# Two causal attention stages under a new planner: second batch's projections among the maxima, banks given out singly, products in two pieces, turns later and split by GpSimd

## The chip, the cores and the metric

The kernel runs on one core of one Trainium2 chip, as one program. Its time is device time in microseconds; several runs are taken, and their median counts. One more run was profiled, and every row below is from that one execution. TensorE is called PE (its weight loads PEld), VectorE DVE, ScalarE ACT, GpSimd POOL, and SyncE SP.

## The reference, cut to what matters

The program computes nine layers on x of 2 batches x 1024 positions x 128: pooled attention, expert network, causal self-attention ("ab"), expert network, linear attention, routed network, causal self-attention ("cb"), routed network; each adds to x. Only the two causal attentions are changed. They have 16 heads of 8 dimensions:

```python
qkv = x @ w_qkv + b_qkv                       # x is layer-normed
scores = einsum('bqhd,bkhd->bhqk', q, k) * HEAD_DIM ** -0.5
# ab: heads 0-3 causal; heads 4-15 only the last 33 keys. cb: all heads causal
w = softmax(where(mask, -inf, scores))
out = einsum('bhqk,bkhd->bqhd', w, v) @ w_out + b_out
```

## The kernel before

One function, `causal_attention`, makes both stages ("ab" with `windowed`, "cb" without). A batch's 1024 queries are two halves of 512 (`c`), and the 16 heads are four groups of 4 (`gr`): 16 chunks a stage. The order is batch 0 with c = 0 then 1, batch 1 with c = 1 then 0, four groups each. In ab three of the four groups are windowed; in the order `[1, 2, 0, 3]` the third is the full one.

Each of the four half-batches `hx` goes through the front: layer-norm on DVE, `xt` (four PE transposes, one ACT copy), `proj` (queries and keys in fp32), `sub` twice (PE takes the rounded bf16 part away, ACT keeps the next part; L1222), and `v` (values, kept by DVE; L1310). SP stores the parts to scratch (L964) and loads them back stacked per group (`stack`, L974), so that one bf16 matmul holds all cross products of the parts: stores and stacks in the order store 0, four stacks of half 0, store 1, four stacks of half 1, stores 2 and 3, the stacks of batch 1.

Then, per chunk: maxima (`max` or `win` units; PE writes masked scores for two heads to a pair of banks, DVE reduces them, L1273 and L1277), 4 windowed units, 8 units for c = 0 and 16 for c = 1. A `turn` closes the chunk: DVE merges the two key halves if c = 1 (L1268), PE transposes the maxima (L1099), and DVE makes three bf16 parts of their negatives with four operations (L1284 to L1290). GpSimd, one chunk after the other, stores them to scratch (L1001), waits, loads them into three more rows of the stacked queries (L1006) and waits before the next. So scores come out of PE with their maxima already subtracted; `score` waits on `max_stacked` for its chunk. ACT takes the exponentials, two banks a step, into fp32 probability buffers `pts` (L1257). `mix` multiplies them with the values on PE, four heads side by side in 32 columns each, adding up in bank 7; ACT keeps the output (L1245), and `den`, `tat`, `out` divide, turn, project and add it to x (L1294, L1296, L1237, L1302).

PE's, ACT's and DVE's orders are written out ahead by one loop in Python, a planner with costs in ns (L806 to L911). The front stands whole ahead of everything in a fixed list (L802). Maxima, turns and late work share two slots of two banks, `2 * (slot % SLOTS)`, in turn; score steps take banks 4, 5, 6 in rotation; there are 6 probability buffers, four of them in the storage of `xn` and `xt`. The turn's transpose stands right behind the chunk's last maximum.

Of the kernel before, what the change touches and what calls it, by code (L numbers as in the profile page):

```python
# [17 lines left out]
P = 128  # L18
# [26 lines left out]
PTS = 6  # L45
SLOTS, E_BANKS, O_BANKS = 2, (4, 5, 6), (7,)
RING = 6
N_TABLES = 31
# [678 lines left out]

def causal_attention(nc, g, name, wqk, wv, wo, col_bq, col_bk, bc_v, bc_o, windowed, scratch, scratch_max):
# [5 lines left out]
    with ExitStack() as ctx:  # L734
# [5 lines left out]
        pt_own = t("pt", [P, PTS - 4, 2 * BANK])  # L740

        pts = ([pt_own[:, j, :] for j in range(PTS - 4)] + [g.xn[:, 8 * j:8 * j + 8, :].rearrange("p t d -> p (t d)") for j in range(2)]
               + [g.xt[:, 2 * BANK * j:2 * BANK * j + 2 * BANK] for j in range(2)])
# [5 lines left out]
        nr, np3 = t("nr", [GH * 4, P]), t("np3", [GH * 4, 2, 3, P], BF16)  # L749
# [18 lines left out]
        def max_units(k):  # L768
            gi, b, gr, c = chunks[k]
            if is_win(gr):  # L770
                return [("win", k, i) for i in range(4 * c, 4 * c + 4)] + [("turn", k)]
            return [("max", k, pair, q, kc) for pair in range(GH // 2) for q in range(4 * c, 4 * c + 4)
                    for kc in range(c + 1)] + [("turn", k)]
# [7 lines left out]
        def max_cost(u):  # L781
            if u[0] == "turn":
                return 900
            if u[0] == "win":
                return 150 + 4 * (P + WINDOW) * 1.04
            return 150 + 2 * min(BANK, P * (u[3] + 1) - BANK * u[4]) * 1.04

        def exp_cost(st):
            if st[0] == "win":
                return 1000  # L790
            c = chunks[st[1]][3]
            return 200 + 2 * (BANK - max(0, P * st[2] - BANK * c)) * 0.83

        def finish(b, tiles):
            out = []
            for k in range(len(tiles) + 2):
                for kind, lag in (("den", 0), ("tat", 1), ("out", 2)):
                    if 0 <= k - lag < len(tiles):
                        out.append((kind, b, tiles[k - lag]))
            return out  # L800

        front = [("xt", 0), ("proj", 0), ("xt", 1), ("sub", 0, 0), ("sub", 0, 1), ("proj", 1), ("v", 0), ("sub", 1, 0), ("sub", 1, 1),  # L802
                 ("xt", 2), ("v", 1), ("proj", 2), ("xt", 3), ("sub", 2, 0), ("sub", 2, 1), ("proj", 3), ("v", 2), ("sub", 3, 0),
                 ("sub", 3, 1), ("v", 3)]
        schedule = [(ev[0], ev) for ev in front]
        units = [u for k in range(len(chunks)) for u in max_units(k)]  # L806
        steps = [st for k in range(len(chunks)) for st in exp_steps(k)]
        last_step, job_of, out_of = {}, {}, {}
        njob, nout, nstep = 0, 0, 0
        pe_at, pe_tiled, dve_at, act_at = 0, True, 0, 0  # L810
        slot_at, bank_at = [0] * SLOTS, [0] * len(E_BANKS)
        turned_at, chunk_end, unit_end, kept_at = {}, {}, {}, 0
        nslot, ndone = 0, 0
        pvs, late, exp_end = [], [], []
        TURN_NS, LATENCY, SWITCH = 7500, 260, 110
        while units or steps or pvs or late:
            options = []
            if units:
                gi = chunks[units[0][1]][0]
                ready = max(slot_at[nslot % SLOTS], dve_at if units[0][0] == "turn" else 0)  # L820
# [50 lines left out]
            elif what == "exp":  # L871
# [16 lines left out]
                if st[0] == "win" or st[3] == 1:  # L888
# [3 lines left out]
                    if last_of_chunk:  # L892
                        nout += 1
# [927 lines left out]
```

## Time and profile before

| what | value |
|---|---|
| median of 3 runs | 1239.3 us (1239.18 to 1240.32) |
| the profiled execution's own time | 1239.71 us |
| its span, first to last instruction | 1238.0 us |
| mean granted PE clock | 0.937 |
| PE busy over the span | 1048.0 us (85%) |
| DVE busy | 765.5 us (62%) |
| ACT busy | 618.2 us (50%) |
| POOL busy | 134.7 us (11%) |
| stage ab, from its last norm statistics to the next stage | about 151 to 351 us |
| stage cb, likewise | about 688 to 1004 us |

The busy shares are means over nine stages with different limits. A matmul's end is modelled, so a busy PE isn't one at its peak. Times of rows are microseconds from the start of the span.

### The profile page before, as it was taken

Reading aid. Unit: us, or ns where it says so; the run is one execution under the profiler, and the core shown is the slowest. Engines: PE = TensorE matmul, PEld = TensorE weight load, DVE = VectorE, ACT = ScalarE, POOL = GpSimd, SP = SyncE. Lnnn points to the kernel's source line nnn. Section 1 sums busy time; section 2 is a strip of 40 time slices with the busy share of each in tenths; the row PEclk is TensorE's granted clock in tenths of the full one; section 3 lists DMA queues with packets and bytes.
Section 4 is the critical chain, followed back from the end, with each engine's and each line's share of the span. In section 5 each row is a group of like instructions: output and inputs, shape, how many; then the busy total and the mean of one; then the engine's idle time right before and its main releaser. Section 6 shows DMA issues by size and latency. Waiting matters only on the chain. (4 is left out here: it accounts for less than half of the span.)

```text
span 1238.0 us, 24959 instructions
## 1 busy us (share of the span) xinstructions
PE 1048.0 (85%) x9222; PEld 743.0 (60%) x9226; DVE 765.5 (62%) x2447; ACT 618.2 (50%) x1200; POOL 134.7 (11%) x213
## 2 busy tenths in 40 slices
PE   4797777889969659999999568888898769999996
PEld 2475734545648348999999333223233249999996
DVE  6895427987353566555555468899985145666552
ACT  2454352466634325554543336577776634555441
POOL 3243312112001000000000111110111000000000
PEclk9898987999989779999999769899999969999998
DMA  4104055200040200000000370010000000000001
GB/s 99 27 2 141 1 180 181 56 5 6 4 141 1 69 1 1 2 1 1 1 2 1 104 248 10 3 54 3 3 4 4 1 1 1 1 2 1 1 1 35
DMA packets 51501, 43.25 MB, mean 35 GB/s; under 512 B 6155, under 2 KB 48632, under 8 KB 51384
## 3 DMA queue, kind: packets, MB, share of 16 engines
q1 hardware_dynamic: 48312, 40.86, 11.2%
q8 instruction: 77, 1.26, 0.4%
q0 software_dynamic: 3072, 0.80, 0.3%
q14 instruction: 40, 0.33, 0.1%
HBM read 26.18 MB, written 14.02 MB: 32 GB/s over the span
## 5 line engine op out<-in xcount | busy, mean ns | idle before, releaser
L1713 DVE SCALAR_TENSOR_TENSOR r_z<-ps,r_comb,r_z 128x128 f32<-128x128 f32 x512 | 159.4, 341 | 170.3 <-issue 136.9
L1488 PEld LDWEIGHTS ps<-e_w,r_ht 128*128 128x128 f32 x2048 | 247.7, 192 | 10.9
L1488 PE MATMUL ps<-e_w,r_ht 128*128 128x128 f32 x2048 | 248.5, 275 | 0.0
L1571 ACT ACTIVATE r_ht<-ps 128x1024 f32<-128x1024 f32 x128 | 129.7, 1023 | 178.5 <-PE ps L1488 176.6
L1488 PE MATMUL ps<-r_xs,e_w 128*128 128x512 f32 x768 | 212.2, 412 | 0.0
L1273 DVE TENSOR_REDUCE cb_mx<-ps 128x2 f32<-128x1024 f32 (+1 forms) x192 | 173.4, 951 | 17.8 <-PE ps L1011 15.6
L1488 PEld LDWEIGHTS ps<-r_xs,e_w 128*128 128x128 f32 x768 | 137.5, 192 | 23.4
L1011 PE MATMUL ps<-ks,qs 61*128 61x512 bf16 (+4 forms) x672 | 97.9, 315 | 8.8 <-DVE cb_mx L1273 7.0
L1257 ACT ACTIVATE xt<-ps 128x512 f32<-128x512 f32 (+4 forms) x192 | 81.7, 477 | 46.3 <-PE ps L1011 44.4
L1257 ACT ACTIVATE xn<-ps 128x512 f32<-128x512 f32 (+4 forms) x192 | 82.4, 482 | 43.0 <-PE ps L1011 41.2
L1011 PE MATMUL ps<-qs,ks 64*128 64x128 bf16 (+4 forms) x840 | 95.9, 275 | 5.9 <-ACT xt L1257 2.2
L1257 ACT ACTIVATE cb_pt<-ps 128x512 f32<-128x512 f32 (+3 forms) x128 | 56.4, 493 | 41.8 <-PE ps L1011 40.2
L1731 POOL TENSOR_TENSOR x<-x,r_z 128x512 f32<-128x512 f32 x8 | 10.2, 1272 | 547.5 <-DVE r_z L1713 547.5
L1011 PEld LDWEIGHTS ps<-mask_k,eye 64*128 64x128 bf16 x640 | 20.3, 95 | 63.8 <-ACT xt L1257 20.5
L1011 PE MATMUL ps<-mask_k,eye 64*128 64x64 bf16 (+1 forms) x640 | 41.4, 208 | 18.5 <-ACT xt L1257 7.7
L1011 PEld LDWEIGHTS ps<-qs,ks 64*128 64x128 bf16 x840 | 38.4, 95 | 30.9 <-ACT xt L1257 9.3
L1011 PEld LDWEIGHTS ps<-ks,qs 61*128 61x128 bf16 x672 | 34.9, 100 | 31.6 <-DVE cb_mx L1273 20.3
L1011 PE MATMUL ps<-mask_q,eye 64*128 64x64 bf16 (+1 forms) x640 | 43.2, 217 | 10.7 <-DVE cb_mx L1273 7.6
L1011 PEld LDWEIGHTS ps<-mask_q,eye 64*128 64x128 bf16 x640 | 24.1, 98 | 45.0 <-DVE cb_mx L1273 24.2
L1273 DVE TENSOR_REDUCE ab_mx<-ps 128x2 f32<-128x1024 f32 (+3 forms) x48 | 43.4, 951 | 5.7 <-PE ps L1011 5.4
L1011 PE MATMUL ps<-xn,va 128*32 128x128 f32 (+4 forms) x560 | 42.9, 397 | 0.6 <-ACT ab_mixed L1245 0.2
L1011 PE MATMUL ps<-xt,va 128*32 128x128 f32 (+4 forms) x552 | 41.5, 390 | 1.5 <-ACT xt L1257 1.1
(320 smaller groups left out, 1603.0 us busy)
## 6 DMA issues: line engine op xcount, KB each, us to landing
f_w<-in_L_ffn_w SPq DMA_DIRECT2D x16, 512.0 KB, 7.6
qs<-scratch SPq DMA_DIRECT2D x64, 96.0 KB, 2.4
ks<-scratch SPq DMA_DIRECT2D x64, 96.0 KB, 2.4
scratch<-ab_mixed SPq DMA_DIRECT2D x8, 384.0 KB, 3.2
scratch<-cb_mixed SPq DMA_DIRECT2D x8, 384.0 KB, 3.1
scratch<-ab_mixed SPq DMA_DIRECT2D x8, 256.0 KB, 3.5
scratch<-cb_mixed SPq DMA_DIRECT2D x8, 256.0 KB, 3.6
x<-n_L_attn_a_hidden_states SPq DMA_DIRECT2D x4, 256.0 KB, 3.8
```

The costliest lines, as they stand in the source:

```text
L1011: mm = lambda o, l, r, a=True, z=True, **k: pe.matmul(o, l, r, start=a, stop=z, **k)
L1257: act.activation(pts[n % PTS][:, BANK * odd + lo:BANK * odd + hi], ps[:, banks[odd], lo:hi], ACT.Exp).then_inc(exped, 1)
L1273: dve.tensor_reduce(mx[:, k % 2, kc, 2 * pair:2 * pair + 2, q % 4], ps[:, bank:bank + 2, 0:n], AX.X, ALU.max).then_inc(a_used, 1)
L1488: mm = lambda o, l, r, a=True, z=True: pe.matmul(o, l, r, start=a, stop=z)
L1571: act.activation(ht[:, k % HBUF, :, :], ps[:, 2 * (k % 2):2 * (k % 2) + 2, :], ACT.Silu).then_inc(h_ready, 1)
L1713: dve.scalar_tensor_tensor(z[:, ti, :], ps[:, 4 + k % 2, P * i:P * i + P], comb[:, n % 2, i, e // EG, e % EG:e % EG + 1], z[:, ti, :], ALU ...
L1731: pool.tensor_tensor(xc, xc, z[:, 4 * c:4 * c + 4, :], ALU.add).then_inc(closed, 1)
```

## The change

A class `Plan` takes the place of the planner loop. It places the front's steps too, in competition with the rest, keeps a time for every one of the eight banks and every probability buffer, and models SP's stores and stacks. Maxima of c = 1 split a query tile's keys in two equal halves (`max_keys`) and no longer into 512 and the rest. A turn's transpose is placed after at least one unit of the next chunk. DVE makes one operation of a turn (the negative into `top`); GpSimd makes the three parts with five operations ahead of its store, and DVE, two chunks on, waits for the fifth of them (`max_step`) and no longer for the store. Products of 384 or 512 columns are made in two pieces. There are seven probability buffers, with `xn` and `xt` halves alternating, so that those of batch 0 can be used while batch 1's front isn't done. Once no maxima are left, scores may also use banks 0, 1, 2, and outputs bank 3. The core of the diff:

```diff
-PTS = 6
-SLOTS, E_BANKS, O_BANKS = 2, (4, 5, 6), (7,)
+PTS_OWN = 3
+PTS = PTS_OWN + 4
 RING = 6
+Q_ORDER = (0, 1, 2, 3)
...
+def max_keys(q, kc):
+
+    n = P * (q + 1) // (q // 4 + 1)
+    return n * kc, n * kc + n
...
+class Plan:
+    HOP, MATMUL_END, OP_END, SWITCH = 110, 165, 90, 90
+    STORE, LOAD, LAND = 660, 450, 2400
+    SPLIT = 384
+    FOR_MAX, FOR_EXP, FOR_LATE, FOR_PV, WINDOW = -1000, -550, -400, (-2500, -2000, -300, 3500, 3500, 3500, 3500, 3500), 100
+    TURN = 8200
...
+    def on_pe(self, ready, tiled, cost):
+        start = max(self.pe + (self.SWITCH if tiled != self.tiled else 0), ready)
+        self.tiled, self.pe = tiled, start + cost
+        return start + cost + self.MATMUL_END + self.HOP
...
+    def choose(self):
+        self.transfer()
+        options = []
+        only_exps = not self.units
+        pairs = ((0, 1), (2, 3)) if self.turned_at or self.n_front < 5 * NC else ((0, 1), (2, 3), (4, 5))
+        single = (3, 2, 1, 0)
+        exp_banks = (4, 5, 6) if not only_exps else (4, 5, 6, 2, 1, 0)
+        out_banks = (7,) if not only_exps else (7, 3)
+        if not self.turned_at:
+            single = (6, 7, 5, 4, 3, 2)
+            pairs = ((0, 1), (2, 3))
+        done = self.front_at
+        for hx in range(NC):
+            for what, need in ((("xt", hx), ()), (("proj", hx), (("xt", hx),)), (("sub", hx, 0), (("proj", hx),)),
+                               (("sub", hx, 1), (("sub", hx, 0),)), (("v", hx), (("xt", hx),))):
+                before = (what[0], hx - 1) + what[2:]
+                if what in done or any(n not in done for n in need) or (hx and before not in done):
+                    continue
+                if what[0] == "xt":
+                    ready = max(self.free(single)[0], 3400 + 1150 * (hx + 1))
+                elif what[0] == "proj":
+                    two = sorted((self.bank_at[b], b) for b in single)[:2]
+                    ready = max(two[1][0], done["xt", hx])
+                elif what[0] == "v":
+                    ready = max(self.free(single)[0], done["xt", hx])
+                else:
+                    ready = self.part_at[hx, what[2]][0]
+                urgent = -3000 + 100 * hx if hx < 2 else -1000 + 100 * hx
+                if what[0] == "v":
+                    urgent += 900
+                options.append((ready, self.pe + urgent, what))
+        if self.units:
+            u = self.units[0]
+            gi, b, gr, c = self.chunks[u[1]]
+            at = self.stacks(gi, c)
+            if u[0] == "turn":
+                self.close_chunk(u)
+                self.units.pop(0)
+                return
+            if at is not None:
+                ready, pair = min((max(self.bank_at[i] for i in p), p) for p in pairs)
+                options.append((max(ready, at), self.dve + self.FOR_MAX, ("unit", u, pair)))
+        if self.pending:
+            u, ready, behind = self.pending[0]
+            if self.n_a > behind or not self.units or self.n_a >= behind and self.units and self.stacks(self.chunks[self.units[0][1]][0], 1) is None:
+                at, bank = self.free(single[:4])
+                options.append((max(at, ready), self.pe - 2000, ("turn", u, bank)))
+        if self.late:
+            at, bank = self.free(single[:4])
+            options.append((max(at, self.late[0][0]), self.dve + self.FOR_LATE, ("late", bank)))
+        if self.steps and self.steps[0][1] in self.turned_at:
+            two = sorted((self.bank_at[b], b) for b in exp_banks)[:2]
+            usable = range(PTS) if self.n_front == 5 * NC else range(PTS - 2 if ("v", 1) in done else PTS_OWN)
+            at, pt = min((self.pt_at[j], j) for j in usable)
+            if at < 1e12:
+                options.append((max(self.turned_at[self.steps[0][1]], two[1][0], at - 400), self.act + self.FOR_EXP, ("exp", [two[0][1], two[1][1]], pt)))
+        if self.jobs and (self.n_front == 5 * NC or ("v", 1) in done and self.chunks[self.jobs[0][1][1][1]][1] == 0):
+            ready, ev, *_ = self.jobs[0]
+            if ev[2]:
+                at, bank = self.free(out_banks)
+                ready = max(ready, at)
+            waiting = self.waiting_steps
+            spare = sum(at < 1e12 for at in self.pt_at)
+            options.append((ready, self.pe + self.FOR_PV[min(spare, 7)], ("pv",)))
+        start = max(self.pe, min(o[0] for o in options))
+        ready, _, what = min((o for o in options if o[0] <= start + self.WINDOW), key=lambda o: o[1])
+        self.place(ready, what)
...
+    def close_chunk(self, u):
+        k = u[1]
+        ready = self.dve
+        if self.chunks[k][3] == 1 and not self.is_win(self.chunks[k][2]):
+            self.events.append(("merge", k, self.n_a))
+            self.merge_count[k] = 1 + max(self.merge_count.values(), default=0)
+            ready = self.on_dve(0, 32)
+        self.pending.append((u, ready + self.OP_END + self.HOP, self.n_a))
...
+                each, ready, r = BANK / 0.6, [ready, ready], 0
+            else:
+                banks, r = self.banks_of[hx], what[2] + 1
+                self.events.append((kind, hx, what[2], banks))
+                each, ready = BANK / 2.4, self.part_at[hx, r - 1]
+            full = [self.on_pe(at, False, each) for at in ready]
+            ends = [self.on_act(at, BANK) for at in full]
+            self.part_at[hx, r] = [at + self.HOP for at in ends]
...
+            pieces = ((BANK - each, BANK),) if st[0] == "win" or each < self.SPLIT else ((BANK - each, BANK - each // 2), (BANK - each // 2, BANK))
+            for j, piece in enumerate(pieces):
+                self.jobs.append((end + self.HOP, (self.n_job, st, pos == 0 and j == 0, n), j == len(pieces) - 1, last, piece))
+                self.n_job += 1
...
+        top, nr, np3 = t("top", [GH * 4, 2, P]), t("nr", [GH * 4, P]), t("np3", [GH * 4, 2, 3, P], BF16)
...
-                pool.wait_ge(max_step, 3 * k + 3)
+                pool.wait_ge(a_used, use_of["turn", k] + 1)
                 if k:
                     pool.wait_ge(max_stacked, 32 * k)
+                pool.tensor_copy(np3[:, k % 2, 0, :], top[:, k % 2, :]).then_inc(max_step, 1)
+                pool.wait_ge(max_step, 5 * k + 1)
+                pool.tensor_tensor(nr[:, :], top[:, k % 2, :], np3[:, k % 2, 0, :], ALU.subtract).then_inc(max_step, 1)
+                pool.wait_ge(max_step, 5 * k + 2)
+                pool.tensor_copy(np3[:, k % 2, 1, :], nr[:, :]).then_inc(max_step, 1)
+                pool.wait_ge(max_step, 5 * k + 3)
+                pool.tensor_tensor(nr[:, :], nr[:, :], np3[:, k % 2, 1, :], ALU.subtract).then_inc(max_step, 1)
+                pool.wait_ge(max_step, 5 * k + 4)
+                pool.tensor_copy(np3[:, k % 2, 2, :], nr[:, :]).then_inc(max_step, 1)
+                pool.wait_ge(max_step, 5 * k + 5)
                 pool.dma_start(scratch_max[k].rearrange("r p q -> p r q"), np3[:, k % 2, :, :]).then_inc(max_stored, 16)
                 pool.wait_ge(max_stored, 16 * k + 16)
...
-                    pe.wait_ge(a_used, u)
-                    if merges[k]:
-                        pe.wait_ge(mx_merged, merges[k])
+                    pe.wait_ge(a_used, last_use[k] + 1)
+                    if k in plan.merge_count:
+                        pe.wait_ge(mx_merged, plan.merge_count[k])
...
+                    n, st, banks, _, pt, read = rest
+                    if read:
+                        act.wait_ge(pv_done, read)
+                    elif pt >= PTS_OWN:
+                        act.wait_ge(norm.turned, 2 * ((pt - PTS_OWN) // 2) + 2)
+                        act.wait_ge(proj, 4 * ((pt - PTS_OWN) // 2) + 4)
+                        act.wait_ge(v_full, 2 * ((pt - PTS_OWN) // 2) + 2)
...
-                        dve.wait_ge(max_stored, 16 * (k - 1))
-                    top = ps[0:GH * 4, bank, 0:P]
-                    dve.tensor_scalar(np3[:, k % 2, 0, :], top, -1.0, None, ALU.mult).then_inc(max_step, 1)
-                    dve.wait_ge(max_step, 3 * k + 1)
-                    dve.scalar_tensor_tensor(nr[:, :], top, -1.0, np3[:, k % 2, 0, :], ALU.mult, ALU.subtract).then_inc(a_used, 1)
-                    dve.wait_ge(a_used, u + 1)
-                    dve.tensor_copy(np3[:, k % 2, 1, :], nr[:, :]).then_inc(max_step, 1)
-                    dve.wait_ge(max_step, 3 * k + 2)
-                    dve.tensor_tensor(np3[:, k % 2, 2, :], nr[:, :], np3[:, k % 2, 1, :], ALU.subtract).then_inc(max_step, 1)
+                        dve.wait_ge(max_step, 5 * (k - 1))
+                    dve.tensor_scalar(top[:, k % 2, :], ps[0:GH * 4, bank, 0:P], -1.0, None, ALU.mult).then_inc(a_used, 1)
...
+                elif kind == "merge":
+                    k, used = rest
+                    dve.wait_ge(a_used, used)
+                    dve.tensor_tensor(mx[:, k % 2, 0, :, :], mx[:, k % 2, 0, :, :], mx[:, k % 2, 1, :, :], ALU.max).then_inc(mx_merged, 1)
```

## Rows read from the trace of the kernel before

**Rows 1.** Stage cb: us; PE, PEld, DVE, ACT, POOL busy; clock, DMA, GB/s.

```profile
710.00:721.30 11.30, 7.95 (x32) 4.43 (x31) 0.69 (x1) 8.69 (x14) 0.00 (x0) 0.92 0.73 236
721.30:737.50 16.20, 8.98 (x99) 3.79 (x98) 14.02 (x21) 0.00 (x0) 1.68 (x3) 0.61 0.85 278
...
775.00:907.00 132.00, 112.25 (x1241) 38.55 (x1237) 118.33 (x156) 91.53 (x200) 11.85 (x22) 0.97 0.05 15
907.00:951.50 44.50, 41.09 (x481) 16.60 (x477) 33.17 (x71) 31.48 (x73) 6.15 (x12) 1.00 0.02 4
951.50:994.00 42.50, 30.91 (x390) 12.73 (x386) 5.53 (x26) 28.30 (x79) 1.65 (x3) 1.00 0.01 2
```

**Rows 2.** The same view, stage ab.

```profile
184.70:199.00 14.30, 9.35 (x97) 4.59 (x96) 12.06 (x22) 0.00 (x0) 1.85 (x3) 0.62 0.90 299
199.00:241.00 42.00, 37.67 (x775) 24.76 (x775) 33.52 (x56) 23.36 (x61) 8.35 (x16) 0.94 0.21 58
```

**Rows 3.** Order of time at the start of cb, and its loads' landing.

```profile
693.58 3.78 PE L1011 MATMUL ps<-xt,c_wqk 128*128 128x512 f32 x4 [0.68 <-ACT xt L1229]
...
701.23 1.98 PE L1011 MATMUL ps<-xt,c_wqk 128*128 128x512 f32 x4 [0.78 <-ACT cb_mixed L1222]
...
703.79 0.91 SPq L974 DMA_DIRECT2D ks<-scratch  x2
...
721.35 0.34 PE L1011 MATMUL ps<-mask_q,eye 64*128 64x128 bf16 x4
...
qs<-scratch SPq DMA_DIRECT2D x64, 96.0 KB, 2.4
```

**Rows 4.** DVE by line in cb (last: ab): busy us, mean ns, idle before.

```profile
L1273 DVE TENSOR_REDUCE cb_mx<-ps 128x2 f32<-128x1024 f32 (+1 forms) x192 | 173.4, 951 | 17.8 <-PE ps L1011 15.6
L1290 DVE TENSOR_TENSOR cb_np<-cb_nr,cb_np 16x128 bf16<-16x128 f32 x16 | 4.5, 280 | 0.5
L1284 DVE TENSOR_SCALAR cb_np<-ps 16x128 bf16<-16x128 f32 x16 | 4.5, 279 | 7.0 <-PE ps L1099 7.0
L1286 DVE SCALAR_TENSOR_TENSOR cb_nr<-ps,cb_np 16x128 f32<-16x128 f32 x16 | 4.5, 278 | 0.6
L1288 DVE CAST cb_np<-cb_nr 16x128 bf16<-16x128 f32 x16 | 3.4, 214 | 0.5
...
L1277 DVE TENSOR_REDUCE ab_mx<-ps 128x4 f32<-128x640 f32 (+1 forms) x48 | 37.2, 801 | 8.8 <-PE ps L1011 8.0
```

**Rows 5.** PE by line in cb.

```profile
L1099 PE MATMUL ps<-ident,cb_mx 128*16 128x128 f32 x16 | 4.5, 283 | 6.4 <-DVE cb_mx L1273 3.3 <-DVE cb_mx L1268 2.7 <-DVE cb_an L1296 0.2
```

**Rows 6.** Order of time on GpSimd (POOL), stage ab.

```profile
207.96 0.53 POOL L1001 DMA_DIRECT2D scratch_max<-ab_np  x1 [3.57 <-DMA qs<-scratch_max]
...
213.21 0.53 POOL L1001 DMA_DIRECT2D scratch_max<-ab_np  x1 [2.18 <-DMA qs<-scratch_max]
```

**Rows 7.** GpSimd's other operations: by line, and in order of time.

```profile
L723 POOL TENSOR_TENSOR x<-x,f_o 128x256 f32<-128x256 f32 x16 | 11.6, 725 | 89.8 <-ACT f_o L672 89.8
L1731 POOL TENSOR_TENSOR x<-x,r_z 128x512 f32<-128x512 f32 x8 | 10.2, 1272 | 547.5 <-DVE r_z L1713 547.5
...
115.84 0.29 POOL L81 TENSOR_SCALAR_AFFINE_SELECT eye<-eye 128x128 bf16<-128x128 bf16 x1
116.27 0.29 POOL L81 TENSOR_SCALAR_AFFINE_SELECT mask_q<-mask_q 128x128 bf16<-128x128 bf16 x1
```

**Rows 8.** Order of time on PE in cb's middle, around two products.

```profile
865.42 0.64 PE L1011 MATMUL ps<-xn,va 128*32 128x256 f32 x8
...
865.99 0.26 PE L1011 MATMUL ps<-mask_k,eye 64*128 64x128 bf16 x4
...
870.57 0.39 PE L1011 MATMUL ps<-ks,qs 61*128 61x512 bf16 x2 [0.71 <-DVE cb_mx L1273]
...
870.89 1.06 PE L1011 MATMUL ps<-cb_pt,va 128*32 128x512 f32 x8
...
871.89 0.26 PE L1011 MATMUL ps<-mask_q,eye 64*128 64x128 bf16 x4
```

More of the change, by code:

```diff
@@ L771, in max_units @@
                 return [("win", k, i) for i in range(4 * c, 4 * c + 4)] + [("turn", k)]
-            return [("max", k, pair, q, kc) for pair in range(GH // 2) for q in range(4 * c, 4 * c + 4)
+            return [("max", k, pair, q, kc) for pair in range(GH // 2) for q in (Q_ORDER if c == 0 else range(4, 8))
                     for kc in range(c + 1)] + [("turn", k)]
@@ L794, in finish @@
[L794 to L814, printed above, removed]
@@ L941, in causal_attention @@
-        merges, n_merged = {}, 0
-        for k, (gi, b, gr, c) in enumerate(chunks):
-            n_merged += c == 1 and not is_win(gr)
-            merges[k] = n_merged if c == 1 and not is_win(gr) else 0
+        plan = Plan(chunks, is_win, max_units, exp_steps)
+        use_of, out_of, last_step = plan.use_of, plan.out_of, plan.last_step
         dens = {}
-        for _, kind, *rest in numbered:
+        last_use = [use_of[max_units(k)[-2]] for k in range(len(chunks))]
+        for kind, *rest in plan.events:
@@ L1210, in _, with keep_part @@
                         mixing = True
-                    mix(*rest)
+                    if chunks[st[1]][1] == 1 and before:
+                        pe.wait_ge(v_ready, NC)
+                    banks_free(before)
+                    mix(st, bank, n, used, piece)
         @block.scalar
         def _(act):
-            def keep_part(slot, hx, r):
+            def keep_part(hx, r, banks):
                 b, half = divmod(hx, 2)
@@ L1261, in _, with take @@
             norm.vector(dve)
-            def take(slot, u, unit):
-                kind, bank = unit[0], bank_of(slot)
-                if kind == "turn" and merges[unit[1]]:
-                    k = unit[1]
-                    dve.wait_ge(a_used, u)
-                    dve.tensor_tensor(mx[:, k % 2, 0, :, :], mx[:, k % 2, 0, :, :], mx[:, k % 2, 1, :, :], ALU.max).then_inc(mx_merged, 1)
+            def take(u, unit, banks):
+                kind, bank = unit[0], banks[0]
                 dve.wait_ge(a_full, u + 1)
```

495 lines of the change are left out of this document (278 added, 217 removed).

## The prediction

> **What bounds the kernel now.** I read the windows of the two causal attention stages first. The change touches nothing else: the banded stage "ab" runs from 151 to 351 us, the full one "cb" from 688 to 1004, and the other 722 us stand. Each stage has a head in which PE and ACT make the projections, a middle in which DVE takes maxima while PE and ACT work on scores, exponentials and products of earlier chunks, and a tail in which the maxima are over. The reader is to see three things [rows 1, 2]. In cb's middle (775 to 907) DVE is busy 118 of 132 us, PE 112 and ACT 92: DVE is nearest to its limit and PE second (85%). In ab's middle PE is the limit: 37.7 of 42 us from 199 on (90%), with DVE at 80%. In the tail of cb no engine is full: PE 30.9 and ACT 28.3 of 42.5 us; they wait for one another over three score banks.
>
> Then I read the order of time at the start of cb. The first group's four loads have been issued by about 704.3 (the last two in 0.91 us from 703.79), and such a load lands 2.4 us after issue, so the first group's queries and keys are there at about 706.7. The first maximum runs at 721.35 [rows 3]: 14.6 us later, because all four half-batches' projections stand ahead of it on PE. Stage ab has the same front, event for event, and its first maximum at 184.7 [rows 2]. In the next stretch, 721.3 to 737.5, only maxima run: PE is busy 9.0 of 16.2 us at a granted clock of 0.61, mostly its lower level [rows 1].
>
> Last the groups by line on DVE and PE, for what a turn costs [rows 4, 5], and GpSimd's own order of time, for its chain of transfers [rows 6].
>
> **The change part by part.**
>
> *Projections of batch 1 among the maxima.* The same 8 transposes, 4 projection matmuls, 8 subtractions and 8 value matmuls per stage move; the order of SP's transfers is unchanged. What starts earlier is the first maximum, at best by the 14.6 us. I take less, as the planner's constants, followed, delay the first half-batch: transposes 0 and 1, projection 0, and then PE is free at 7.83 us of its own clock while the first subtraction is ready at 7.95, just outside its window of 0.1; so projection 1 goes first. One projection took 3.78 us at the low clock and about 2 warm [rows 3], so the first store, and with it the first load, comes 2 to 4 us later. First maximum at 710 in cb: 11 us gained, bounds 9 and 14. The same in ab: 11. What is left of batch 1's front then lies in the stretch where only maxima run, where PE has 7 idle us in cb and 5 in ab [rows 1, 2]. With six banks instead of two slots most of it will be done in PE's waits before 710. I add 1 us in cb (0 to 4) and, as ab's PE is full later, 2 in ab (0 to 5). Without that cover the two half-batches would cost their PE time, of which the 8.0 us busy between 710 and 721.3 [rows 1] are the greater part.
>
> *Turns later, and split by GpSimd.* DVE loses L1286, L1288 and L1290: 4.5 + 3.4 + 4.5 us and 1.6 of gaps in cb, 14.0 for 16 turns. DVE also idles 7.0 us ahead of L1284, and PE 6.4 ahead of the turn's transpose L1099, because that transpose stands right behind the last maximum; a turn issued one unit later takes most of this away. Together (14.0 + 7.0) / 16 = 1.3 us per turn [rows 4, 5]. It counts where DVE sets the pace: about 10 turns between 737.5 and 907, so 13 us in cb at most, and nothing if PE becomes the limit at once. I take 7. From 907 to 951.5 PE is 92% busy [rows 1] and I take nothing. In ab, where PE is the limit, PE's own wait is what returns: 4 (0 to 8).
>
> *The price of the split.* GpSimd now makes five dependent operations of 16x128 ahead of each store. No row has them. Its two-input operation takes 1272 ns at 512 elements and 725 at 256, so 450 at 128; one-input ones of 128 lie near the select's 290 [rows 7]. The step of that select's chain, 0.43 us, holds 0.14 of waiting. Sum: 2 x 0.45 + 3 x 0.30 + 5 x 0.14 = 2.5 us, bounds 2.2 (five at 0.29) and 3.0 (five at 0.45). Where a chunk has 16 maxima of 0.95 us [rows 4] this is only latency, hidden by the chunk of exponentials in hand. But GpSimd's loop is serial: split, store, wait, two loads, wait, next. Its cycle is 5.25 us now [rows 6] and becomes 7.75. In ab's windowed chunks the maxima take DVE only four times 0.80 us [rows 4], in cb's four opening ones about 6 in all, and TURN (8.2 us) knows nothing of a queue on GpSimd. Behind the scores that wait on `max_stacked` stand the next maxima on PE, and DVE itself waits on `max_step` when it is two chunks ahead. PE has 37.7 us of work for the six or so chunks between 199 and 241 [rows 2], 6.3 for each, so about 1 us of each chunk's lag shows. I take 5 in ab and 2 in cb; bounds 0 and 12, 0 and 10. The Trainium skill speaks against this part (GPSIMD Engine Reference, When to use GPSIMD: elementwise work belongs on VectorE, GpSimd is about twice as slow on two inputs); by that rule moving the split there pays only while its lag is covered, and no run here shows that yet.
>
> *Products in two pieces.* 64 more pieces in cb and 16 in ab (steps with 384 or 512 columns in the one unwindowed group of ab, in all groups of cb), each again 8 PE instructions. A product of 512 columns runs from 870.89 to the next PE start at 871.89, 1.00 us; one of 256 from 865.42 to 865.99, 0.57. Two halves cost 2 x 0.57 - 1.00 = 0.14 more. Going into a product costs about 0.1: a pair of 512-column maxima, 0.21 us at 2.4 GHz, holds PE from 870.57 to 870.89 when a product follows [rows 8]. So a piece costs from nothing (halves that follow on one another) to 0.25 us (set apart by scores): in cb's middle 48 pieces, 0 to 12 us of PE. With PE at 112 of 132 that fits, and it is why I took 7 and not 13 above. In ab: 0 to 4 us; I take 1. The Trainium skill's TensorEngine Tiling (Array Packing), Tiling Modes, says that changing the tiling mode drains the engine. The 0.1 us on the way into a product agrees; by it every piece set apart pays twice, and the sum would sit at the 0.25 end.
>
> *Even halves for the maxima, a seventh probability buffer, banks singly.* The columns that DVE reduces are the same, so I cost the even split at nothing: DVE's 173.4 us stay [rows 4]. The buffers and banks matter in the tail, where scores may use six banks and outputs two: 42.5 us go toward PE's 30.9 plus its fills. I take 5 (0 to 10).
>
> **Sum.** cb: -11 + 1 + 2 - 7 - 5 = -20. ab: -11 + 2 + 5 + 1 - 4 = -7. Together -27 on the profiled execution's 1239.7, so 1213. The median of the runs, 1239.3, differs by less than a measurement can tell; 0.2% (2.5 us) is about what can be told from no change.
>
> **The rivals.**
>
> *Everything feeds* (0.17). GpSimd's lag stays covered (7 us fewer) and DVE's relief comes out whole (13 and 8 instead of 7 and 4): 10 more. 1213 - 17 = 1196. For it: DVE's 90% in cb's middle. Against: PE at 90% in ab.
>
> *PE is the limit after all* (0.17). The relief is worth nothing (11 given back), and cb's 48 middle pieces cost up to 0.25 each, of which about 8 us show. 1213 + 19 = 1232. For it: PE's second place everywhere, and the drains. Against: PE's busy time holds pipeline ends, so there is more room than 85% says.
>
> *GpSimd's chain sets the pace* (0.13), on the other side. Place: the 20 short chunks (12 windowed in ab, 8 with c = 0 in cb). If each adds its 2.5 us to PE's queue, that is 50 instead of 7: 1213 + 43 = 1256. It makes the kernel slower from the point where 34 us show, about 14 of the 20. For it: GpSimd in ab already waits only on its own loads from chunk to chunk (5.25 us), and the plan does not know it. Against: PE's 6 to 7 us a chunk, and two chunks of slack on DVE.
>
> *That the change does not do what it says*, the front staying whole ahead of the maxima, would still give most of the start, as six banks let ACT drain it faster; that lies within the first case.
>
> **How the numbers follow.** The likeliest, with 0.53, is the sum, 1213; its terms' bounds, not all at once, give 1198 to 1228. Eight in ten: 1190 takes in most of the first rival, 1238 most of the second; the third stays out. Faster by over 0.2% (below 1236.8): 0.53 + 0.17 + 0.12 of the second's 0.17 = 0.82. Within: 0.04. Slower: 0.13 + 0.01 = 0.14.
>
> **What would show it.** The first maximum in cb near 710. One DVE operation of 16x128 per turn instead of four, and GpSimd's cycle near 7.8 us in ab's short chunks. In cb's middle c = 1 chunks some 1 us shorter and PE above 90%. PE's wait for the loads `qs<-scratch_max` at some 5 to 15 us in the two stages. In the tail ACT above 75%. Wrong: long waits of PE for those loads or for GpSimd's pieces (third rival), or cb's middle as long as before with PE full (second).

## The result and the profile after

The changed kernel takes 1183.3 us (median of 4 runs, 1182.57 to 1187.22) against 1239.2 for the kernel before on the same chip: a ratio of 0.9558, 95% interval 0.9532 to 0.9584. That is 56 us where 27 were forecast, and below the range (1190 to 1238): the direction was right, the size wrong by a factor of two.

I read both traces by the same marks: a stage's length from one step of its norm statistics to the first step of the next stage's, and inside it the 16 transposes of the turns. Stage ab fell from 198.1 to 182.1 us, cb from 314.8 to 277.2; the rest moved by 2.9. The windows of cb below go from the fifth turn (the first with c = 1) to the twelfth, from there to the sixteenth, and from there, the tail, to the stage's end. Columns: stretch, its length, then busy time and number of instructions of PE, PEld, DVE, ACT and POOL, granted clock, DMA share and GB/s. Before:

```profile
773.10:904.80 131.70, 112.16 (x1234) 38.53 (x1234) 118.05 (x154) 91.45 (x200) 11.56 (x21) 0.97 0.05 15
904.80:949.80 45.00, 41.50 (x498) 16.97 (x494) 33.83 (x72) 31.22 (x72) 6.61 (x12) 1.00 0.02 4
949.80:1004.40 54.60, 39.32 (x430) 18.19 (x430) 11.48 (x55) 31.36 (x88) 1.65 (x3) 0.92 0.01 2
```

After, with the stretch up to the first maximum ahead of them:

```profile
670.90:694.20 23.30, 19.85 (x79) 10.61 (x80) 7.65 (x28) 15.32 (x26) 4.94 (x4) 0.82 0.39 126
742.80:857.70 114.90, 106.38 (x1461) 44.80 (x1461) 110.83 (x133) 85.71 (x189) 23.58 (x56) 1.00 0.06 17
857.70:887.30 29.60, 28.91 (x455) 13.41 (x451) 25.26 (x36) 23.37 (x50) 13.47 (x32) 1.00 0.03 6
887.30:948.10 60.80, 55.12 (x725) 27.58 (x721) 15.87 (x75) 45.19 (x126) 3.37 (x8) 1.00 0.01 2
```

From the fifth turn to the end 231.3 us became 205.3. PE is busy there for nearly as long (193.0 and 190.4 us, at a granted clock of 0.92 to 1.00 before and 1.00 after), but that is 93% of the time where it was 83%. DVE stood idle 13.7 of the 131.7 us of the seven c = 1 chunks, and stands idle 4.1 of 114.9. The tail got longer, since the maxima end earlier and leave more exponentials behind: 126 ACT instructions where there were 88. The first maximum comes 23.3 us into cb, 32.5 before.

The groups of DVE and PE that answer to [rows 4, 5] (busy time, mean ns, idle time ahead):

```profile
L1451 DVE TENSOR_REDUCE cb_mx<-ps 128x2 f32<-128x256 f32 (+2 forms) x192 | 172.7, 952 | 11.2 <-PE ps L1174 9.7
L1461 DVE TENSOR_SCALAR cb_top<-ps 16x128 f32<-16x128 f32 x16 | 4.4, 275 | 2.6 <-PE ps L1264 2.5
L1264 PE MATMUL ps<-ident,cb_mx 128*16 128x128 f32 x16 | 4.6, 288 | 3.0 <-DVE cb_mx L1451 3.0
```

One DVE operation a turn is left of four. GpSimd's split, in a short chunk of ab, in order of time (start, length):

```profile
216.82 0.28 POOL L1154 CAST ab_np<-ab_top 16x128 bf16<-16x128 f32 x1 [1.41 <-DMA qs<-scratch_max]
217.18 0.42 POOL L1156 TENSOR_TENSOR ab_nr<-ab_top,ab_np 16x128 f32<-16x128 f32 x1
...
219.08 0.56 POOL L1164 DMA_DIRECT2D scratch_max<-ab_np  x1 [0.29 <-POOL ab_np L1162]
221.08 1.13 POOL L1169 DMA_DIRECT2D qs<-scratch_max  x2 [1.44 <-DMA scratch_max<-ab_np]
223.69 0.28 POOL L1154 CAST ab_np<-ab_top 16x128 bf16<-16x128 f32 x1 [1.48 <-DMA qs<-scratch_max]
```

The split takes 2.3 us and the cycle 6.9 (216.82 to 223.69), where it was 5.25 [rows 6]; 2.5 and 7.75 were forecast.

### The profile page after: what moved, and what is told of

The parts are those of the page before. It is cut to its first block and busy times, and to the rows that moved or that the text cites. A ratio compares the mean times of both kernels' runs of the same rounds, so it can differ in the third digit from the quotient of the medians.

```text
span 1181.5 us, 26604 instructions
## 1 busy us (share of the span) xinstructions
PE 1036.3 (88%) x9866; PEld 757.2 (64%) x9866; DVE 741.4 (63%) x2351; ACT 614.9 (52%) x1200; POOL 189.6 (16%) x373
## 5 line engine op out<-in xcount | busy, mean ns | idle before, releaser
L1664 PEld LDWEIGHTS ps<-e_w,r_ht 128*128 128x128 f32 x2048 | 247.7, 192 | 10.9
L1451 DVE TENSOR_REDUCE cb_mx<-ps 128x2 f32<-128x256 f32 (+2 forms) x192 | 172.7, 952 | 11.2 <-PE ps L1174 9.7
L1438 ACT ACTIVATE cb_pt<-ps 128x512 f32<-128x512 f32 (+2 forms) x192 | 85.4, 503 | 46.7 <-PE ps L1174 46.0
L1174 PE MATMUL ps<-ks,qs 61*128 61x160 bf16 (+6 forms) x672 | 98.7, 311 | 1.8 <-DVE cb_mx L1451 1.2
L1174 PE MATMUL ps<-cb_pt,va 128*32 128x256 f32 (+2 forms) x644 | 90.5, 371 | 0.0
L1438 ACT ACTIVATE xn<-ps 128x512 f32<-128x512 f32 (+4 forms) x148 | 66.5, 506 | 23.2 <-PE ps L1174 22.3
L1438 ACT ACTIVATE xt<-ps 128x512 f32<-128x512 f32 (+4 forms) x148 | 59.4, 457 | 22.3 <-PE ps L1174 21.0
L1174 PE MATMUL ps<-xn,va 128*32 128x256 f32 (+3 forms) x616 | 66.7, 334 | 0.5
L1174 PE MATMUL ps<-xt,va 128*32 128x256 f32 (+3 forms) x604 | 60.4, 314 | 0.2
L1438 ACT ACTIVATE ab_pt<-ps 128x320 f32<-128x320 f32 (+4 forms) x88 | 36.2, 464 | 34.7 <-PE ps L1174 34.4
L1174 PEld LDWEIGHTS ps<-ks,qs 61*128 61x128 bf16 x672 | 37.1, 98 | 21.6 <-DVE cb_mx L1451 8.0
L1455 DVE TENSOR_REDUCE ab_mx<-ps 128x4 f32<-128x640 f32 (+1 forms) x48 | 37.8, 807 | 15.3 <-PE ps L1174 15.0
```

Of the source, the lines that this page charges most:

```text
L1174: mm = lambda o, l, r, a=True, z=True, **k: pe.matmul(o, l, r, start=a, stop=z, **k)
L1438: act.activation(pts[pt][:, BANK * odd + lo:BANK * odd + hi], ps[:, banks[odd], lo:hi], ACT.Exp).then_inc(exped, 1)
L1451: dve.tensor_reduce(mx[:, k % 2, kc, 2 * pair:2 * pair + 2, q % 4], ps[:, bank:bank + 2, 0:n], AX.X, ALU.max).then_inc(a_used, 1)
L1455: dve.tensor_reduce(mx[:, k % 2, 0, :, i % 4].rearrange("p (h o) -> p o h", o=2), ps[:, bank:bank + 2, 0:2 * n].rearrange("p o (h k) -> p ...
L1664: mm = lambda o, l, r, a=True, z=True: pe.matmul(o, l, r, start=a, stop=z)
```

## The experiments

All runs in one table: the median of four to ten executions, and, from each profiled execution, the lengths in us. "c = 1 chunk" is a seventh of the time from cb's fifth to its twelfth turn, "last four" from its twelfth to its sixteenth. The kernel before, run again beside each group of experiments, took 1239.2 to 1241.1, so 2 us between two kernels are not told from nothing. The profiled execution of e4 took 1210.7 us, 5.7 above that kernel's median, at a granted clock of 0.85 in ab's tail: its length of ab is that execution's and not typical.

| kernel | time | ab | cb | c = 1 chunk | last four | tail of cb |
|---|---|---|---|---|---|---|
| before | 1239.2 | 198.1 | 314.8 | 18.8 | 45.0 | 54.6 |
| after | 1183.3 | 182.1 | 277.2 | 16.4 | 29.7 | 60.8 |
| e1 three parts by DVE | 1186.4 | 177.1 | 282.7 | 16.9 | 32.1 | 60.4 |
| e2 turn at once | 1235.6 | 198.0 | 309.2 | 18.5 | 36.1 | 68.4 |
| e3 products whole | 1193.4 | 181.8 | 284.3 | 17.5 | 33.6 | 55.4 |
| e4 two slots | 1204.9 | 200.0 | 282.7 | 16.2 | 29.9 | 68.5 |
| e5 no tail banks | 1202.9 | 185.3 | 290.2 | 16.4 | 29.3 | 74.3 |
| e6 front first | 1184.6 | 185.2 | 275.3 | 16.4 | 29.3 | 59.1 |
| e7 keys 512 and rest | 1187.0 | 185.2 | 278.8 | 17.4 | 30.8 | 53.3 |
| e8 turn in line | 1191.4 | 186.9 | 277.6 | 17.5 | 32.4 | 51.0 |
| e9 all old rules | 1221.5 | 192.7 | 305.3 | 19.0 | 34.5 | 63.3 |
| e11 two slots, no tail banks | 1220.1 | 192.6 | 301.5 | 16.4 | 29.9 | 85.2 |
| e12 split by stage | 1178.9 | 177.1 | 276.8 | 16.4 | 29.6 | 60.4 |
| e13 and second half held | 1174.3 | 173.5 | 274.0 | 16.4 | 29.6 | 60.4 |
| e14 new banks, else old rules | 1201.3 | 182.6 | 290.6 | 18.9 | 35.9 | 46.8 |
| e15 before, split by GpSimd | 1244.1 | 204.4 | 314.2 | 18.4 | 45.0 | 56.1 |
| e10 before, even keys | 1236.7 | 199.0 | 314.6 | 18.7 | 42.4 | 55.0 |
| e16 front first, four banks | 1196.0 | 191.0 | 283.6 | 16.4 | 29.7 | 60.8 |

A kernel with another rule gets another order from the planner, so a few us of each difference can be the order's; e1, e12 and e15 keep the order event for event. The seventh probability buffer was taken away only together with other rules, so its own share isn't shown. The two theories at the start: DVE's relief came out whole, or the two slots of two banks had been the hidden limit.

**One part undone at a time.**

The parts made by DVE (waits and counts left out of these lines):

```diff
-                    dve.tensor_scalar(top[:, k % 2, :], ps[0:GH * 4, bank, 0:P], -1.0, None, ALU.mult)
+                    dve.tensor_scalar(np3[:, k % 2, 0, :], top, -1.0, None, ALU.mult)
+                    dve.scalar_tensor_tensor(nr[:, :], top, -1.0, np3[:, k % 2, 0, :], ALU.mult, ALU.subtract)
+                    dve.tensor_copy(np3[:, k % 2, 1, :], nr[:, :])
+                    dve.tensor_tensor(np3[:, k % 2, 2, :], nr[:, :], np3[:, k % 2, 1, :], ALU.subtract)
```

> The kernel after with one thing undone: DVE makes the three parts again with four operations per turn, GpSimd only moves them; the orders of all engines stay as they are, event for event. Theory 'relief whole' (the 30 us that the prediction lacks are mostly DVE's time, as DVE is busy 90.3 of 94 us from 756 to 850): 14 us of DVE come back in cb, all but those of the four last chunks shown, some 10, and in ab 4; less what GpSimd's shorter cycle gives back: 1193 to 1199. Theory 'banks' (the two slots of two banks held maxima, turns and late work up, and their end gave the 30 us): at most 1188. By the terms of the prediction the relief by the split and the lag of GpSimd's chain cancel: 1183.

The time is 3.1 us longer, but the two stages together only 0.5, cb 5.5 longer and ab 5.0 shorter; the rest lies in stages that the edit doesn't touch. "Relief whole" falls as the main cause. The shape is that of the prediction: relief where DVE is the limit, lag where chunks are short.

The turn forced onto PE right behind the last maximum:

```diff
-            if self.n_a > behind or not self.units or self.n_a >= behind and ...
-                at, bank = self.free(single[:4])
-                options.append((max(at, ready), self.pe - 2000, ("turn", u, bank)))
+            at, bank = self.free(single[:4])
+            options = [(max(at, ready), self.pe - 9000, ("turn", u, bank))]
+            self.place(max(at, ready), options[0][2])
+            return
```

> The kernel after, but the planner places a chunk's turn right behind the chunk's last maximum, as before. Theory 'relief whole': PE waits again for the last maximum (its idle time there 3.0 us in cb after, 6.4 before) and DVE for the transpose (2.6 after, 7.0 before), about 8 us over the two stages and more where DVE is the limit: 1189 to 1194, and the scores start no earlier. Theory 'banks': the turn in a bank of its own costs little wherever it stands: 1183 to 1187.

Both expectations missed: 52 us. PE itself stands idle 45.4 us ahead of the 32 transposes of turns, 11.3 before:

```profile
L1265 PE MATMUL ps<-ident,cb_mx 128*16 128x128 f32 x16 | 4.7, 295 | 25.8 <-DVE cb_mx L1487 14.4 <-DVE cb_mx L1452 11.5
L1265 PE MATMUL ps<-ident,ab_mx 128*16 128x128 f32 x16 | 4.5, 281 | 19.6 <-DVE ab_mx L1456 12.2 <-DVE ab_mx L1487 4.2 <-DVE ab_mx L1452 3.2
```

This undid more than the change had done, as the kernel before lets scores and products stand between. So the milder form, in which only maxima may not pass (the 56 us in what was expected of it count the wait of the weight loads as well):

```diff
-            if self.n_a > behind or not self.units or self.n_a >= behind and ...
+            if True:
...
-        if self.units:
+        if self.units and not self.pending:
```

> The kernel after, but no maximum overtakes a turn: the turn's transpose is the next thing on PE after its chunk's last maximum among what DVE works on, while scores, products and late work may stand between, as before. Theory 'turn later' (its place made the shorter c = 1 chunks, 18.5 us each where PE stood still for every turn, 16.4 after): half or more of these 2 us a chunk come back, and DVE's idle time ahead of turns goes from 2.6 to 7 us or more: 1195 to 1215. Theory 'standstill' (that run lost its 50 us by PE's 56 us of idle time ahead of turns alone): 1184 to 1190, as predicted for this part (7.0 of DVE and 3.4 of PE in cb).

8.1 us: a c = 1 chunk is 1.1 us longer, but cb as a whole only 0.4, since the tail is 9.8 shorter; ab loses 4.8. The time lies between the two ranges, nearer to "standstill"; of "turn later" the chunks held (half of the 2 us came back), but DVE's idle time ahead of cb's turns rose only from 2.6 to 5.0. So e2's 52 us say nothing of the change.

Products and keys:

```diff
-    SPLIT = 384
+    SPLIT = 10000
```

> The kernel after with every product in one piece. If a piece costs what the prediction took (0 to 0.25 us, 80 more pieces) and PE is the limit, PE gets up to 11 us back: 1174 to 1182. If the pieces give PE shorter blocks between which maxima can stand, so that DVE is fed in time, one piece makes DVE wait: 1186 to 1193. If they are worth nothing either way: 1182 to 1185.

```diff
-    n = P * (q + 1) // (q // 4 + 1)
-    return n * kc, n * kc + n
+    return BANK * kc, min(BANK * kc + BANK, P * (q + 1))
```

> The kernel after, with the keys of a maximum split into 512 and the rest again, in kernel and planner alike. The prediction: the columns are the same, nothing: 1182 to 1185. Rival: a unit of 128 columns holds DVE about 0.35 us, less than PE needs to deliver the next one behind a product, so DVE starves behind short units, in each of the 32 pairs of units of c = 1 with a rest of 128 or 256: some 0.5 us a chunk and more, 1188 to 1195.

Whole products cost 10.0 us; uneven keys 3.7, which hardly stands out of the spread (1185.6 to 1189.6 against 1182.6 to 1187.2). In both a c = 1 chunk is 1.0 us longer, of which a shorter tail gives 5.4 and 7.5 us back, and DVE's idle time ahead of cb's maxima, 11.2 us after, rises to:

```profile
L1451 DVE TENSOR_REDUCE cb_mx<-ps 128x2 f32<-128x256 f32 (+2 forms) x192 | 174.0, 954 | 23.2 <-PE ps L1174 22.2
```

with whole products, and with uneven keys to:

```profile
L1450 DVE TENSOR_REDUCE cb_mx<-ps 128x2 f32<-128x1024 f32 (+1 forms) x192 | 173.9, 954 | 18.2 <-PE ps L1173 16.9
```

(A unit of 128 columns held DVE 0.42 us, where 0.35 had been taken.) So the pieces do cost PE something (from cb's fifth turn on it is busy 185.5 us with whole products, 190.4 with 469 instructions more, 59 pieces at 0.08 on average), but DVE waits less, and that is worth more.

The front:

```diff
-            if at is not None:
+            if at is not None and self.n_front == 5 * NC:
```

> The kernel after, with no maximum before all 20 steps of the front are placed. By the prediction's first term the projections of batch 1 among the maxima bring the first maximum 11 us forward in each stage: 1205 (that is +22). By the trace after, only the last values and the last subtractions still lie behind the first maximum there, and the six banks do it: the first maximum comes 1 to 3 us later in each stage, and the end at most as much: 1183 to 1189.

Within 1.3 us of after. The projections of batch 1 among the maxima, the first item of the change, are worth nothing that these runs show.

**The banks.** Two slots in rotation for maxima, turns and late work; no banks beyond 4 to 6 for scores and 7 for outputs; and both:

```diff
+    def slot(self):
+        pair = ((0, 1), (2, 3))[self.n_slot % 2]
+        return max(self.bank_at[b] for b in pair), pair
...
-                ready, pair = min((max(self.bank_at[i] for i in p), p) for p in pairs)
+                ready, pair = self.slot()
...
```

> The kernel after, but maxima, turns and late work take the two pairs (0,1) and (2,3) in strict rotation, one user a pair, as before; all else of the new planner stays. Theory 'banks': most of the missing 30 us comes back, the c = 0 chunks of batch 1 in cb take 40 to 45 us again (31.4 after) and each c = 1 chunk about 1 us more: 1200 to 1213. Theory 'relief whole', or that the order itself (when late work and products are placed) made the gain: at most 1189, with the c = 0 chunks at 32 to 35 us.

```diff
-        exp_banks = (4, 5, 6) if not only_exps else (4, 5, 6, 2, 1, 0)
-        out_banks = (7,) if not only_exps else (7, 3)
+        exp_banks = (4, 5, 6)
+        out_banks = (7,)
...
```

> The kernel after, with scores held to banks 4, 5, 6 and outputs to bank 7 to the end, as before. The prediction gave the tail's banks 5 us in cb (0 to 10) and nothing in ab: 1188. Theory 'order': what gives is when things are placed, the banks nothing: 1182 to 1185. Theory 'tail': the two-slot run lost 18 us in ab and 5 in cb, nearly all behind the last maximum, where scores stood on the slots' banks; if scores keep off them, late work in ab is not pushed back, and ab ends earlier than after: 1176 to 1182.

> The kernel after with the two slots in rotation for maxima, turns and late work, and without the banks of the tail: to be read against the run without tail banks, 1202.9. If slots of two banks hold up maxima or late work by themselves: 1210 or more. If banks singly are worth nothing in the middle and the slots hurt only where scores stand on their banks in the tail: 1199 to 1206.

21.6, 19.6 and 36.8 us. The last surprised me twice: the slots cost 17 us on top of the missing tail banks, and none of it lies in the middle, where a c = 1 chunk takes 16.4 us with either. All of it lies behind the last turns. ab's tail is 45.9 us after, 48.4 without tail banks, 57.2 with the slots as well, each at a granted clock of 1.00; cb's is 60.8, 74.3 and 85.2. So the slots did not hold up maxima (that half of "banks" falls, though e4's time lies in its range). In ab they leave more for the tail: 781 PE instructions there, where after and without tail banks have 714. In cb, what PE's weight loads wait for in the tail, after (engine, line, what for: sum, times, longest):

```profile
PEld ps L1174 <- ACT cb_pt L1438: 4.3, 14, 0.5
PEld ps L1174 <- ACT xt L1438: 2.6, 6, 0.6
...
PEld ps L1174 <- ACT xn L1438: 1.6, 5, 0.4
```

and without tail banks:

```profile
PEld ps L1174 <- ACT cb_pt L1438: 14.4, 25, 1.3
PEld ps L1174 <- ACT xt L1438: 4.7, 11, 0.8
PEld ps L1174 <- ACT xn L1438: 4.2, 11, 0.7
```

and with the slots as well (e11):

```profile
PEld ps L1181 <- ACT cb_pt L1445: 13.4, 23, 1.3
...
PEld ps L1181 <- ACT xt L1445: 4.0, 9, 0.8
PEld ps L1181 <- ACT xn L1445: 3.9, 10, 0.7
```

Without tail banks these loads wait 23.3 us for ACT, in place of 8.5: the scores wait for banks that ACT hasn't emptied. The slots add nothing to that (21.3). The 10.9 us by which they lengthen cb's tail are PE's own time: 71.6 us busy for 749 instructions, where without tail banks alone it is 60.2 for 731, at a granted clock of 0.78 and 0.95. The four executions of e11 fit this: three took 1219.6 to 1221.6 us at a mean clock of 0.928 to 0.930, and one 1211.1 at 0.939. So some 8 of the slots' 17 us seem to stand apart from the clock, most of them in ab, and the rest goes with it; why the clock falls further with the slots, these runs don't show.

**All old rules, and the banks alone.**

> The new planner with all the old rules together: three parts by DVE, no maximum past a turn, products whole, keys 512 and the rest, six buffers, two slots in rotation, no tail banks, no maximum ahead of the front's end. What stays new is the front on six banks and the planner's own choice of order. Single undoing cost 3.1, 8.1, 10.0, 3.7 and 19.6 us, together 44.5. Theory 'each counts' (the rules take different shares): 1223 to 1235, and what remains to the kernel before is the 18 us of the earlier start. Theory 'one cover' (PE and DVE are both nearly full, so that losses hide behind one another): 1205 to 1215.

> The old rules under the new planner as before, except that the banks are new: given singly, with the tail's banks. Theory 'banks': they alone make the 37 us, and the other rules only show when taken away one by one: 1183 to 1190. Theory 'only together' (a shorter middle moves work into the tail, and only the tail's banks let that work run quickly; without the shorter middle there is less for them to do): 1198 to 1212.

Both leave the new planner, with the front first and six probability buffers. They close a square of four kernels (feeding: the split, later turns, pieces, even keys, the early maxima, the seventh buffer):

| | old feeding | new feeding |
|---|---|---|
| old banks | 1221.5 | 1220.1 |
| new banks | 1201.3 | 1183.3 |

With the old banks the feeding rules are worth 1.4 us, with the new ones 18.0; the banks are worth 20.2 us with the old feeding, 36.8 with the new. "Only together" held. How strongly depends on the clock: with e11's execution of 1211.1 in place of its median, feeding is worth 10 with the old banks, and the banks 28 with the new feeding. The tails show why. With old feeding and new banks (e14):

```profile
750.20:882.60 132.40, 115.23 (x1272) 42.68 (x1272) 119.93 (x164) 93.11 (x205) 11.56 (x21) 1.00 0.05 15
...
918.50:965.30 46.80, 41.05 (x494) 18.73 (x494) 11.73 (x56) 36.38 (x103) 1.65 (x3) 1.00 0.01 2
```

With new feeding and old banks (e11):

```profile
754.90:869.40 114.50, 105.42 (x1432) 43.32 (x1432) 108.89 (x126) 84.53 (x186) 23.57 (x56) 0.99 0.07 17
...
899.30:984.50 85.20, 71.62 (x749) 34.09 (x747) 17.55 (x79) 49.40 (x130) 3.37 (x8) 0.78 0.01 2
```

And with both old (e9):

```profile
756.10:888.80 132.70, 114.81 (x1283) 42.76 (x1283) 118.77 (x156) 94.34 (x207) 11.55 (x21) 1.00 0.05 15
...
923.40:986.70 63.30, 48.41 (x505) 23.05 (x505) 15.55 (x74) 37.30 (x101) 1.65 (x3) 0.94 0.01 2
```

Feeding shortens the seven c = 1 chunks by 18 us with either banks, and leaves the tail more to do: 126 ACT instructions for 103 with the new banks, 130 for 101 with the old. With the new banks that costs the tail 14.0 us, with the old 21.9, of which the lower clock is a part.

e9 also shows what the planner does without the new rules: from cb's fifth turn to its end it takes 230.6 us, before 231.3. Its last four turns took 34.5 us in place of 45.0, and its tail 63.3 in place of 54.6: late work moved from the one to the other, for nothing.

**The kernel before with one part.** The same split by GpSimd in its order, and even keys:

> The kernel before, with the three parts made by GpSimd and the orders unchanged. By the prediction's terms (7 us of DVE's relief at most, 7 of lag): about even. With the banks of old in the tail the relief should be lost there and ab's 5 us of lag stay: 1240 to 1246. If GpSimd's chain sets the pace (the prediction's third rival): 1260 or more. If the relief counts by itself: 1230 to 1236.

> The kernel before, with a maximum's keys in two even halves, planner costs alike. If even halves feed DVE by themselves (1.0 us a c = 1 chunk when taken from the kernel after): 1230 to 1236. If the gain is lost in the tail with the banks of old: 1237 to 1242.

The split by itself makes the kernel before slower: 1.0038 of its time, interval 1.0023 to 1.0053. ab is 6.3 us longer, cb 0.6 shorter. Even keys measured 0.9965 (0.9953 to 0.9978), but the two stages of its profiled execution are as long as before, so I can't place those 3 us.

**The start.** Front first, on banks 0 to 3:

```diff
-            single = (6, 7, 5, 4, 3, 2)
+            single = (3, 2, 1, 0)
...
-            if at is not None:
+            if at is not None and self.n_front == 5 * NC:
...
-        choice = (6, 7, 5, 4, 3, 2) if not self.turned_at else (3, 2, 1, 0)
+        choice = (3, 2, 1, 0)
```

> As the run with the front first, and the front held to banks 0 to 3, the four that it had before. If the earlier start (9 us a stage) came from the six banks: the first maximum comes 6 to 9 us later in each stage, 1196 to 1203. If it came from the order in which the planner places the front's steps, with each bank given out by itself: at most 1189.

11.4 us slower than the front first on six banks; cb's first maximum comes 29.5 us into the stage, not 24.5. So of the 9 us that a stage's start gained, 5 are the six banks; the other 3 to 4 come with the four banks given out singly and in the planner's order, which these runs don't part.

**Versions that beat both.** The split by DVE in ab and by GpSimd in cb; then also the second half-batch's projection held back:

```diff
+                if not windowed:
...
-                    (("proj", hx), (("xt", hx),))
+                    (("proj", hx), (("xt", hx),) + (("sub", 0, 1),) * (hx == 1))
```

> The kernel after, with the three parts by DVE in ab and by GpSimd in cb, the orders unchanged. The run with all of them on DVE ended ab 5.0 us earlier and cb 5.5 us later than after. If these two are independent: 1177 to 1180. If ab's 5 us were chance of that run: 1182 to 1185.

> As the run with the split by stage, and the second half-batch's projection isn't placed before the first one's last subtraction, so that the first store, and with it the first load and the first maximum, comes earlier (in the kernel after the store's six issues end 7.6 us into cb, before the change 5.1). If the start passes on to the end: 2 us in each stage, 1173 to 1176. If PE, 93% busy from cb's fifth turn to its end, takes it back, or the second half-batch is then late: 1177 to 1183.

1178.9 and 1174.3 us; the last is 0.946 of the kernel before (0.9438 to 0.9483), 9 us faster than the change. Both came out as added up from e1 and from the start. The first store's six issues, after:

```profile
677.69 7.62 SPq L1117 DMA_DIRECT2D scratch<-cb_mixed  x6
```

and with the second projection held back:

```profile
671.01 5.14 SPq L1117 DMA_DIRECT2D scratch<-cb_mixed  x6
```

They take 7.6 and 5.1 us, and end 14.4 and 12.0 us into cb (in what was expected, the 7.6 and 5.1 stand as the time into the stage).

## Why the prediction was wrong, by its steps

Along one path through the runs the 56 us are 17.8 for what e9 keeps (the front on six banks and the planner's order), 20.2 for the banks (e14) and 18.0 for the feeding rules. The prediction's terms for these were 19 (the start, less what lies uncovered), 5 and 3. So the start held, and banks and feeding each gave 15 us more. Along another path, feeding first, the shares are others (1.4 and 36.8), which is itself what the sum had wrong.

- *Start, 11 in each stage.* Measured 8.8 in ab and 9.2 in cb: the size is nearly right, within the bounds 9 and 14 in cb, and the loss of 2 to 4 us at the first store was real (e13 took 1 to 2 back). The reason was wrong: not the maxima among the projections (e6: nothing); 5 of the 9 are the front's six banks (e16), and the runs don't part the rest. The prediction had this only on the side, as "would still give most of the start", so that the size came out is in part luck.
- *Split and later turns, 7 + 4 of relief against 2 + 5 of lag.* Net forecast: cb 5 gained, ab 1 lost. The split alone gave 5.5 in cb and lost 5.0 in ab (e1), the later turn gave 0.4 and 4.8 (e8): net 5.9 gained and 0.2 lost. The sums held, the lag too: PE waited 6.8 us for the loads of `qs<-scratch_max` (3.6 before), in the 5 to 15 named, and the split alone on the kernel before costs ab 6.3 us (e15). That cb's sum held is in part luck: the later turn is worth 1.1 us in each c = 1 chunk, and the tail takes it back. The Trainium skill (GPSIMD Engine Reference, When to use GPSIMD) puts such work on VectorE; here GpSimd's two-input operation took 0.42 us and DVE's 0.28 [rows 4], 1.5 times as long, and moving it paid only in cb, where the lag is covered.
- *Pieces, 1 us lost in ab and a reason for taking less in cb.* Wrong sign: 10.0 us gained. The price was nearly as taken (0.08 us a piece, bounds 0 and 0.25), but I asked only what a piece costs PE, not what a whole product does to the maxima that wait behind it: DVE's idle time ahead of cb's maxima goes from 11.2 to 23.2 us. The rule of the Trainium skill that a change of tiling mode drains the engine (TensorEngine Tiling (Array Packing), Tiling Modes) agrees with the trace only in that a piece costs something: 0.08 us, and not the 0.25 at which the prediction put the sum by it. The gain came from another engine's wait.
- *Even halves, nothing.* 3.7 us when undone, hardly clear of the spread. The columns are the same indeed (172.7 us); DVE's waits are not.
- *"From 907 to 951.5 PE is 92% busy and I take nothing."* That stretch, between the twelfth and sixteenth turns, became 15.3 us shorter. 10.5 of it is late work moved into the tail (e9), where it costs 8.7. I read a share of busy time as a limit without asking whose work it was.
- *Tail, 5 (0 to 10), in cb alone; banks singly, nothing for themselves.* **This is the step that failed most.** The tail's banks measured 19.6 us (13.0 of it in cb and 3.2 in ab by the stages), with the single banks 36.8 (28 at e11's better clock). I bounded the term by the tail as it stood, 42.5 us toward PE's 30.9, and added the gains up. But a faster middle makes a longer tail: the worth of the banks grows with the feeding, from 20.2 to 36.8 (28 at the better clock).

The likeliest case, 1213, and also *Everything feeds*, 1196, added up terms that depend on one another. The other two rivals did not come about: a c = 1 chunk is 2.4 us shorter with PE busy 93% of it (106.4 of 114.9 us), where the second had PE full at the old length, and PE's 6.8 us for GpSimd's loads are no pace.

## What to carry to other kernels

Where a stage has a middle under one limit and a tail under another, cost a change to the middle together with what it hands to the tail; a speed-up of the middle alone can be worth 1 us (10 at a better clock), and 18 with the tail's resource freed. A block of work on a full engine has two prices, its own time and the wait of whoever is queued behind it, and cutting it can pay although its own time rises. Judge each move of work between engines stage by stage: the same split gave 5 us in one stage and cost 5 in the other.

## What the runs showed of the hardware

The granted clock can be part of the price of short banks. In e11's tail, in stretches of 15 us (the last 10.5):

```profile
929.00:944.00 15.00, 13.42 (x166) 6.68 (x158) 3.87 (x17) 11.54 (x30) 0.00 (x0) 1.00 0.01 2
944.00:959.00 15.00, 11.75 (x147) 4.96 (x146) 1.12 (x6) 8.33 (x24) 0.00 (x0) 0.72 0.01 2
959.00:974.00 15.00, 10.95 (x111) 4.48 (x108) 0.00 (x0) 7.60 (x20) 0.00 (x0) 0.50 0.01 1
974.00:984.50 10.50, 7.01 (x27) 5.05 (x25) 4.87 (x23) 1.06 (x4) 0.00 (x0) 0.50 0.00 0
```

The clock falls from 1.00 to 0.50 (from 2.4 to 1.2 GHz) while PE's weight loads wait again and again for ACT (13.4 + 4.0 + 3.9 us in that tail), and stays there to the end. PE's busy time in that tail is 71.6 us for 749 instructions; after, at 1.00 throughout, it is 55.1 for 725. In e5's tail the same waits come to 23.3 us and the clock to 0.95, so the waits alone don't say how far it falls. A busy time of PE compared between two kernels has to be read beside the clock.
